# Cross-attention block: the gathered rows of q and k moved to three of every seven partitions, the mask rows placed between them

## The chip, the core and the metric

The kernel runs on one core of one Trainium2 chip. The metric is the time of one execution on the device in microseconds (us). Before the change it is 783.61 us, the median of 3 runs (782.18 to 784.01). The profile is of one more execution, which took 780.9 us, of which 779.0 us lie between its first and its last instruction (the span).

## The reference, cut to what matters

```
x: 32 x 256 x 256, ctx: 32 x 77 x 256, mask: 32 x 256 x 77 (True: this key is hidden)
xq  = layer_norm(x, qn_w, qn_b);   c = layer_norm(ctx, cn_w, cn_b)
q   = xq @ q_w                     -> 16 heads of 16
k,v = c @ kv_w                     -> 16 heads of 16 each
attn = q k^T / 4;  attn = where(mask, -3.4e38, attn);  attn = softmax(attn)
x = x + (attn v) @ proj_w + proj_b
x = x + gelu(layer_norm(x, n2_w, n2_b) @ fc1_w + fc1_b) @ fc2_w + fc2_b      (hidden: 1024)
```

All of it is in float32.

## The kernel before, in words

The 32 batches are worked in 16 pairs. A function `body(j, ...)` on every engine works pair j: attention scores, softmax and projection of pair j, the MLP's first matrix of pair j, the second one of pair j - 1, and, mixed in, the preparation of pair j + 1 (normalised and transposed inputs, k, q, v, row maxima). The code is written in Bass: each engine has its own instruction stream in the order in which it is written, and streams meet only at semaphores. A stream that waits holds up all that is written behind it. Before the first body stands a prologue, in which weights are loaded and split and pair 0 is prepared.

Products keep float32 accuracy by splitting each operand in a high and a low part (`_hi`, `_lo`) and adding three products. For the scores this is done in one matmul per head: the contraction runs over the partitions of `QM` (q side) and `KM` (k side), which hold, before the change, these rows: 77 rows of the mask (partitions 0 to 76; on the k side a diagonal of minus 2^100, so that a hidden key is pushed down), then 48 rows, three for each of the 16 dimensions of a head (q high, q low, q high against k high, k high, k low; partitions 77 to 124, term a of dimension d at 77 + 3d + a), and two rows for the shift by the row maximum. `QR` and `KR` are the same for the row maxima: 77 mask rows, then 48 rows that hold three heads, 16 rows each.

q and k come out of the projections with (head, dimension) on the partitions, and the rows above need the dimension on the partitions and the head in the free direction. They go by way of memory outside the core: `store_q_part` and `store_k_part` write `q_hi`, `q_lo`, `k_hi`, `k_lo` to `qd` and `kd`, and `gather_q_for_maxima`, `gather_k_for_maxima`, `gather_q_for_scores`, `gather_k_for_scores` (in the prologue `first_q_for_maxima` and `first_q_for_scores`) read them back, one run of 512 tokens for each head and dimension (2 KB, 1 KB in the prologue), in an order written out on SP's queue. The mask rows are written by engines, as copies of the uint8 tile `mask_u8` to all heads: `QR`'s by POOL (`mask_rows_for_maxima`), `QM`'s by ACT in four parts (`mask_for_scores`, in the prologue `first_mask_for_scores`). Before the change the mask copies (partitions 0 to 76) and the gathers (77 to 124) touch different partitions, and neither waits for the other; the gathers for scores wait for the last scores of the pair before (`s_mm`).

Two chains matter for the text below. The maxima of a pair need q stored, gathered into `QR` and landed (`qr_loaded`). In body j ACT's `high_o` (L627) waits until the stores of q of pair j + 1 have landed (`q_stored`), since `oT_hi` lies where `q_hi` lay; POOL's `low_o` (L518) follows it, and TensorE's `project` follows that. Where TensorE would have nothing to do the kernel issues matmuls whose results nobody reads (`keep_warm`, L1200): 13 of them ahead of the first scores of pair 0, 8 ahead of its projection.

Of the kernel before, what the change touches and what calls it, by code (L numbers as in the profile page):

```python
# [9 lines left out]
def xattn_block(nc, x, ctx, maskT, vec_columns, q_w, kv_w, proj_rows, proj_b, fc1_w, fc2_w, fc2_b, out):  # L10
# [16 lines left out]
    NB = 2  # L27
# [13 lines left out]
    RROWS = QROWS + M  # L41
    RBANKS = TT * RG // 2
# [6 lines left out]
    with es:  # L49
# [28 lines left out]
        mask_u8 = sb("mask_u8", [M, NB, N], maskT.dtype)  # L78
# [32 lines left out]
        with ExitStack() as before_g:  # L111
            def raw(name, k, n):
                return before_g.enter_context(nc.sbuf_tensor(name, [P, k, n], F32))
            raw_w1, raw_w2 = raw("raw_w1", KC, HID), raw("raw_w2", HC, C)
            raw_q, raw_kv, raw_p = raw("raw_q", KC, C), raw("raw_kv", KC, 2 * C), raw("raw_p", G, C)
            pat_m, pat_r = raw("pat_m", 1, MX), raw("pat_r", 1, MX)
            count = raw("count", 1, MX)
            bv_in = raw("bv_in", KC, MX)
# [116 lines left out]
        QM_LOADS, QR_LOADS, K_STORES, Q_STORES = 6 * 16, 6 * 16, 2 * 16, 4 * 16  # L235
# [26 lines left out]

        def gather_k_for_maxima(eng, j):
            if not isinstance(j, int) or j > 0:
                eng.wait_ge(k_stored, k_stores(j + 1))
            for_max = KR[M:RROWS].bitcast(F32).rearrange("p h b m -> p h (b m)")
# [33 lines left out]
        def _(sp):  # L300
# [38 lines left out]
            def gather_q_for_maxima(j):  # L339
                sp.wait_ge(q_stored, q_stores(j + 1))  # L340
                sp.dma_start(QR[M:RROWS, 0:RG - 1].bitcast(F32),
                             qd[0, 0:(RG - 1) * QROWS].rearrange("(g r) n -> r g n", r=QROWS)).then_inc(qr_loaded, 16)
                sp.dma_start(QR[M:RROWS, RG - 1].bitcast(F32), qd[0, H * D - QROWS:]).then_inc(qr_loaded, 16)

            def first_q_for_maxima(b, done):
                toks = slice(b * N, (b + 1) * N)
                sp.dma_start(QR[M:RROWS, 0:RG - 1, toks].bitcast(F32),
                             qd[0, 0:(RG - 1) * QROWS, toks].rearrange("(g r) n -> r g n", r=QROWS)).then_inc(done, 16)
                sp.dma_start(QR[M:RROWS, RG - 1, toks].bitcast(F32), qd[0, H * D - QROWS:, toks]).then_inc(done, 16)

# [48 lines left out]
            spread_first_shift(sp, 0)  # L399
            first_q_for_scores(1, (0, 1, 2), qm_late)  # L400
# [4 lines left out]
            def body(j, par, mlp, prep, ahead):  # L405
# [3 lines left out]
                if prep:  # L409
# [26 lines left out]
        def _(pool):  # L436
# [4 lines left out]
            pool.memset(pat_m[:], 0.0).then_inc(patterns, 1)  # L441
            pool.memset(pat_r[:], 0.0).then_inc(patterns, 1)
# [3 lines left out]
            pool.wait_ge(patterns, 2)  # L446
            pool.affine_select(out=pat_m[:, 0, 0:M], in_=pat_m[:, 0, 0:M], compare_op=ALU.not_equal, fill=-BIG, base=0,
                               pattern=[[-1, M]], channel_multiplier=1).then_inc(patterns, 1)
            pool.affine_select(out=pat_r[:, 0, 0:M], in_=pat_r[:, 0, 0:M], compare_op=ALU.not_equal, fill=-BIG, base=0,
                               pattern=[[-1, M]], channel_multiplier=1).then_inc(patterns, 1)  # L450
            pool.affine_select(out=pat_m[:, 0, M:MX], in_=pat_m[:, 0, M:MX], compare_op=ALU.not_equal, fill=-BIG, base=-ALIVE,
                               pattern=[[0, 1]], channel_multiplier=1).then_inc(patterns, 1)
            pool.wait_ge(patterns, 5)
            pool.affine_select(out=pat_m[:, 0, 0:M], in_=pat_m[:, 0, 0:M], compare_op=ALU.not_equal, fill=1.0, base=-SHIFT,
# [42 lines left out]
            def mask_rows_for_maxima(j):  # L497
# [4 lines left out]
                pool.tensor_copy(QR[0:M], mask_u8[:].rearrange("p b n -> p (b n)").unsqueeze(1).to_broadcast([M, RG, TN])).then_inc(mask_max, 1)  # L502
# [48 lines left out]
        def _(act):  # L551
# [19 lines left out]
            def score_patterns(heads):  # L571
                act.wait_ge(patterns, 6)
                act.activation(KM[:, heads].rearrange("p h b m -> p (h b) m"),
                               pat_m[0:SROWS].to_broadcast([SROWS, (H // 2) * NB, MX]), ACT.Copy).then_inc(pat_done, 1)

            def first_mask_for_scores(b, done):
                for n in range(MASK_PARTS):
                    heads = slice(n * (H // MASK_PARTS), (n + 1) * (H // MASK_PARTS))
                    act.activation(QM[0:M, heads, b * N:(b + 1) * N], mask_u8[:, b].unsqueeze(1).to_broadcast([M, H // MASK_PARTS, N]),
# [49 lines left out]
            def mask_for_maxima(j):  # L629
                act.wait_ge(mask_loaded, 16 * (j + 1))  # L630
                act.wait_ge(r_mm, RBANKS * j)
                act.activation(QR[0:M], mask_u8[:].rearrange("p b n -> p (b n)").unsqueeze(1).to_broadcast([M, RG, TN]),
# [779 lines left out]
```

## Time and profile before

| | us |
|---|---|
| median of 3 runs | 783.61 (782.18 to 784.01) |
| the profiled execution | 780.9 |
| its span | 779.0 |
| TensorE busy in it | 755.7 (97%) |
| VectorE busy | 600.8 (77%) |
| ScalarE busy | 525.2 (67%) |
| GpSimd busy | 225.4 (29%) |

PE is TensorE, DVE VectorE, ACT ScalarE, POOL GpSimd, SPq the queue on which SyncE issues transfers. The page divides the span in 40 slices of 19.5 us and gives for each how busy the 16 DMA engines were; a body takes 45 to 46 us, so a pattern of the slices repeats some two and a half slices later. A busy DMA engine is one that has a packet under way, however slowly that packet moves, so its share and the GB/s beside it have to be read together.

### The profile page before, as it was taken

To read this page: it belongs to the slowest core of one execution; us is meant where nothing else is said; L and a number is where in the kernel's file an instruction comes from. 1 tells how busy PE (TensorE), PEld (TensorE's weight loads), DVE (VectorE), ACT (ScalarE), POOL (GpSimd) and SP (SyncE) were. 2 spreads that over 40 slices of the span, in tenths; PEclk is the share of its full clock that TensorE was granted. 3 is DMA by queue.
4 is the path that set the end of the run, shared out by engine and by line. 5 is a ranking of instruction groups with operands and counts; after the bars stand their busy time and mean duration, and the time that the engine had idled before them with its cause. 6 is when DMAs were issued, how large, how long until landed. Compare 5 with 4: busy or idle time off the path is not lost.

```text
span 779.0 us, 17095 instructions
## 1 busy us (share of the span) xinstructions
PE 755.7 (97%) x5647; PEld 636.6 (82%) x5647; DVE 600.8 (77%) x1376; ACT 525.2 (67%) x776; POOL 225.4 (29%) x217
## 2 busy tenths in 40 slices
PE   8796999999999999999999999999999999999998
PEld 7665788797988879798887979888797988879687
DVE  6777778788887888788787888878787888867453
ACT  5755776767677676767767676776767677676732
POOL 3153240423324042332404233240423324041230
PEclk9899999999999999999999999999999999999999
DMA  7999486694948759494875949487594948649100
GB/s 254 173 170 135 93 157 110 156 125 124 140 114 160 113 151 127 130 135 109 161 113 151 127 132 135 107 161 113 152 127 133 137 104 162 112 115 130 32 28 28
DMA packets 90869, 99.93 MB, mean 128 GB/s; under 512 B 8854, under 2 KB 66166, under 8 KB 90838
## 3 DMA queue, kind: packets, MB, share of 16 engines
q1 hardware_dynamic: 90134, 98.83, 68.0%
q10 hardware_dynamic: 704, 0.69, 0.3%
q8 instruction: 18, 0.29, 0.2%
q14 instruction: 13, 0.11, 0.1%
HBM read 68.18 MB, written 30.28 MB: 126 GB/s over the span
## 4 chain that ended last, share of the span: by engine, by line
PE 81%; DMA 7%; DVE 3%; ACT 3%; issue 3%; SPq 1%; ACTq 0%; POOL 0%; DVEq 0%; POOLq 0%
PE A L1042 25%; PE F L1042 14%; PE ST L1126 8%; PE A L1135 7%; PE F L1180 7%; PE F L1181 6%; PE F L1182 6%; PE ST L1096 3%; DMA QR<-qd 3%; PE A L1151 2%; PE A L1096 1%; DMA kd<-k_lo 1%; ACT probs L620 1%; ACT L714 1%; DMA qd<-q_lo 1%
## 5 line engine op out<-in xcount | busy, mean ns | idle before, releaser
L620 ACT ACTIVATE probs<-ST 78x512 f32<-78x512 f32 x256 | 137.5, 587 | 51.0 <-PE ST L1126 46.8
L1180 PE MATMUL F<-w_hi,g_hi 128*128 128x256 f32 x480 | 138.4, 288 | 0.0
L1181 PE MATMUL F<-w_lo,g_hi 128*128 128x256 f32 x480 | 134.3, 280 | 0.0
L1182 PE MATMUL F<-w_hi,g_lo 128*128 128x256 f32 x480 | 134.2, 280 | 0.0
L720 DVE TENSOR_TENSOR g_lo<-g_f,g_hi 128x512 fp32r<-128x512 f32 x128 | 88.2, 689 | 33.2 <-ACT g_hi L654 30.7
L640 ACT ACTIVATE QM<-mask_u 77x2048 fp32r<-77x2048 uint8 x60 | 111.2, 1901 | 0.0
L1126 PE MATMUL ST<-QM,KM 127*78 127x256 f32 x512 | 94.6, 296 | 4.5 <-ACT probs L620 2.2
L1180 PEld LDWEIGHTS F<-w_hi,g_hi 128*128 128x128 f32 x480 | 90.4, 188 | 6.2 <-issue 6.2
L1126 PEld LDWEIGHTS ST<-QM,KM 127*78 127x78 f32 x512 | 59.0, 146 | 39.0 <-ACT probs L620 30.6
L1181 PEld LDWEIGHTS F<-w_lo,g_hi 128*128 128x128 f32 x480 | 90.7, 189 | 0.0
L1182 PEld LDWEIGHTS F<-w_hi,g_lo 128*128 128x128 f32 x480 | 90.2, 188 | 0.0
L501 POOL TENSOR_TENSOR pool_carrier<-eps 128x1 f32<-128x1 f32 x15 | 2.9, 193 | 274.0 <-DVE g_hi L851 269.1
L518 POOL TENSOR_TENSOR oT_lo<-g_f,oT_hi 128x512 fp32r<-128x512 f32 x32 | 41.6, 1299 | 138.3 <-ACT oT_hi L627 138.3
L645 ACT ACTIVATE xT_hi<-A 128x512 fp32r<-128x512 f32 x32 | 17.4, 595 | 88.8 <-PE A L1151 88.8
L791 DVE TENSOR_REDUCE shift<-ST 128x6 f32<-128x462 f32 (+1 forms) x120 | 63.3, 569 | 16.8 <-PE ST L1096 15.4
L1135 PE MATMUL A<-probs,V 78*32 78x256 f32 x1024 | 68.7, 385 | 0.4 <-ACT probs L620 0.4
L652 ACT ACTIVATE g_f<-F,bias 128x512 f32<-128x512 f32 x64 | 44.1, 689 | 34.0 <-issue 20.1
L808 DVE STREAM_TRANSPOSE o_tok<-A 128x512 f32<-128x512 f32 x64 | 43.1, 693 | 20.3 <-PE A L1135 20.3
L652 ACT ACTIVATE g_f<-A,bias 128x512 f32<-128x512 f32 x64 | 44.1, 689 | 19.6 <-PE A L1042 14.3
L1042 PE MATMUL F<-xT_hi,w_hi 128*128 128x512 f32 x128 | 52.5, 410 | 0.3 <-DVE xT_lo L720 0.3
L1042 PE MATMUL A<-xT_hi,w_hi 128*128 128x512 f32 x128 | 51.8, 405 | 0.0
L720 DVE TENSOR_TENSOR xT_lo<-A,xT_hi 128x512 fp32r<-128x512 f32 x64 | 42.7, 688 | 11.7 <-ACT xT_hi L645 10.7
(188 smaller groups left out, 1916.0 us busy)
## 6 DMA issues: line engine op xcount, KB each, us to landing
QM<-qd SPq DMA_DIRECT2D x45, 512.0 KB, 14.9
xa<-in_x SPq DMA_DIRECT2D x16, 512.0 KB, 4.0
qd<-q_hi SPq DMA_DIRECT2D x32, 256.0 KB, 2.1
xin<-in_x SPq DMA_DIRECT2D x16, 512.0 KB, 5.6
qd<-q_lo SPq DMA_DIRECT2D x30, 256.0 KB, 2.0
out<-xin SPq DMA_DIRECT2D x30, 256.0 KB, 7.6
KM<-kd SPq DMA_DIRECT2D x48, 156.0 KB, 6.9
QR<-qd SPq DMA_DIRECT2D x15, 480.0 KB, 5.4
```

The lines of the kernel that those rows point to most:

```text
L620: act.activation(probs[:, quad % NSLOT, 2 * (p % 2):2 * (p % 2) + 2], ST[p % 2][0:MX].rearrange("p (h n) -> p h n", n=N), ACT.Exp, scale=S ...
L640: act.activation(QM[0:M, heads], mask_u8[:].rearrange("p b n -> p (b n)").unsqueeze(1).to_broadcast([M, H // MASK_PARTS, TN]), ACT.Copy).t ...
L652: act.activation(g_f[k % 2][:], FC1[k % 4][:], ACT.Gelu, bias=b1).then_inc(gelu_done, 1)
L720: return dve.tensor_tensor(dst, src, hi.bitcast(F32), ALU.subtract)
L791: dve.tensor_reduce(shift[:, 6 * c:6 * c + n, t], max_bank(r)[:, 0:n * MX].rearrange("p (h m) -> p h m", m=MX)[:, :, 0:M], X, ALU.max).the ...
L808: dve.transpose(o_tok[:, qq].rearrange("p n e -> p (n e)"), A[2 * b + qq][:]).then_inc(o_tok_done, 1)
L1042: last = pe.matmul(dst, a, b, start=(n == 0), stop=(n == 3 * len(terms) - 1))
L1126: last = pe.matmul(ST[p % 2][0:MX, i * N:(i + 1) * N], KM[:, h, b], QM[:, h, b * N:(b + 1) * N], start=True, stop=True)
L1135: last = pe.matmul(A[2 * b + qq][32 * i:32 * (i + 1), g * N:(g + 1) * N], V[:, b, 4 * q + i], probs[:, quad % NSLOT, i], start=True, stop= ...
L1180: pe.matmul(dst, g_hi[:, k, tok], w2_hi[:, k], start=(k == 0), stop=False)
L1181: pe.matmul(dst, g_hi[:, k, tok], w2_lo[:, k], start=False, stop=False)
L1182: last = pe.matmul(dst, g_lo[:, k, tok], w2_hi[:, k], start=False, stop=(k == HC - 1))
```

## The change

The 48 gathered rows no longer lie side by side. Term a of dimension d lies at partition 7d + a (`term_rows`), that is on partitions 0, 1, 2, 7, 8, 9, ... 105, 106, 107. The first 64 mask rows lie on the four partitions between (7i + 3 to 7i + 6), the last 13 on partitions 112 to 124. For `QR` and `KR` the row 7d + a now holds dimension d of head 3g + a, so each gather goes to 16 partitions.

Since mask rows and gathered rows now interleave, the mask copy writes all 125 partitions. The host lays the mask out in 125 rows, with zeros where the gathered rows will be, `mask_u8` and its load have 125 rows, and every gather waits until the mask copy under it is done: the gathers for maxima wait for `mask_max`, those for scores for `mask_qk`. The gather for scores is cut in two halves of 8 heads; the second is issued behind the first half of the output's store. The patterns of `KM` and `KR` are one tile `pat` instead of two. In the prologue ACT writes the first batch's mask rows of `QM` earlier, in pieces between other steps. The 13 `keep_warm` matmuls ahead of the first scores become 2.

```diff
@@ sizes
-        mask_u8 = sb("mask_u8", [M, NB, N], maskT.dtype)
+        mask_u8 = sb("mask_u8", [RROWS, NB, N], maskT.dtype)
+        def term_rows(a):
+            return slice(a, a + STEP * (D - 1) + 1, STEP)          # STEP = 7
@@ gather_k_for_maxima
-            for a in range(3):
-                eng.dma_start(for_max[a * D:(a + 1) * D, a:H - 1:3], per_head[:, a:H - 1:3]).then_inc(qr_loaded, 16)
-            eng.dma_start(for_max[2 * D:, H - 1:H], per_head[:, H - 1:H]).then_inc(qr_loaded, 16)
+            for a in range(3):
+                eng.dma_start(KR[term_rows(a), a:H:3]..., per_head[:, a:H:3]).then_inc(qr_loaded, 16)
@@ gather_k_for_scores
-                eng.dma_start(KM[M + a:SHIFT:3].bitcast(F32).rearrange("p h b m -> p h (b m)"),
+                eng.dma_start(KM[term_rows(a)].bitcast(F32).rearrange("p h b m -> p h (b m)"),
@@ gather_q_for_maxima
                 sp.wait_ge(q_stored, q_stores(j + 1))
-                sp.dma_start(QR[M:RROWS, 0:RG - 1].bitcast(F32),
-                             qd[0, 0:(RG - 1) * QROWS].rearrange("(g r) n -> r g n", r=QROWS)).then_inc(qr_loaded, 16)
-                sp.dma_start(QR[M:RROWS, RG - 1].bitcast(F32), qd[0, H * D - QROWS:]).then_inc(qr_loaded, 16)
+                sp.wait_ge(mask_max, j + 1)
+                per_head = qd[0].rearrange("(h d) n -> d h n", d=D)
+                for a in range(3):
+                    sp.dma_start(QR[term_rows(a), 0:(H - a + 2) // 3].bitcast(F32), per_head[:, a:H:3]).then_inc(qr_loaded, 16)
@@ gather_q_for_scores
-            def gather_q_for_scores(j):
-                sp.wait_ge(s_mm, PB * j)
+            def gather_q_for_scores(j, half):
+                sp.wait_ge(mask_qk, MASK_PARTS * j + (half + 1) * MASK_PARTS // 2)
+                heads = slice(half * H // 2, (half + 1) * H // 2)
                 for a, part in enumerate((0, 1, 0)):
-                    sp.dma_start(QM[M + a:SHIFT:3].bitcast(F32),
-                                 qd[part].rearrange("(h d) n -> d h n", d=D)).then_inc(qm_loaded, 16)
+                    sp.dma_start(QM[term_rows(a), heads].bitcast(F32),
+                                 qd[part].rearrange("(h d) n -> d h n", d=D)[:, heads]).then_inc(qm_loaded, 16)
@@ SyncE, body
-                    gather_q_for_scores(j + 1)
+                    gather_q_for_scores(j + 1, 0)
                 if mlp:
                     store(j - 1, 1 - par, 0)
+                if prep:
+                    gather_q_for_scores(j + 1, 1)
@@ GpSimd, body
-                pool.tensor_copy(QR[0:M], mask_u8[:]...to_broadcast([M, RG, TN])).then_inc(mask_max, 1)
+                pool.tensor_copy(QR[0:RROWS], mask_u8[:]...to_broadcast([RROWS, RG, TN])).then_inc(mask_max, 1)
@@ ScalarE, prologue
             mask_for_maxima(0)
+            first_mask_for_scores(0, mask_first, (0, 1))
             qkv_weights_high()
             score_patterns(slice(0, H // 2))
             first_cT_high()
+            first_mask_for_scores(0, mask_first, (2,))
             first_xT_high(1)
             first_xT_high(0)
+            first_mask_for_scores(0, mask_first, (3,))
...
-            first_mask_for_scores(0, mask_first)
+            first_mask_for_scores(1, mask_qk)
             for n in range(4, 8):
                 mlp_weight_high(n)
             first_shift_rows(0)
-            first_mask_for_scores(1, mask_qk)
             first_shift_rows(1)
@@ TensorE, body
                 if not mlp:
-                    keep_warm(F[0], 13)
+                    keep_warm(F[0], 2)
@@ host
+    rows = _np.where(key < 64, 7 * (key // 4) + 3 + key % 4, key + 48)
+    laid_out['mask_BxSxS2_bk0'] = _np.zeros((m.shape[0], 125, m.shape[1]), m.dtype)
+    laid_out['mask_BxSxS2_bk0'][:, rows] = m.transpose(0, 2, 1)
```

How the rows of the instruction streams move is shown at two places. The first is ACT's prologue. Before (QM gets its mask rows from `mask_u` behind the weights' high parts `w_hi`, first batch then second):

```order
L632 ACTIVATE QR<-mask_u 77x3072
L561 ACTIVATE kvw_hi<-raw_kv,columns 128x512 x2
L561 ACTIVATE qw_hi<-raw_q,columns 128x256 x2
L573 ACTIVATE KM<-pat_m 127x1248
L565 ACTIVATE cT_hi<-A 128x312
L569 ACTIVATE xT_hi<-A 128x512 x2
L603 ACTIVATE k_hi<-A,bias 128x2x77 x2
...
L595 ACTIVATE w_hi<-raw_w,columns 128x512 x2
L579 ACTIVATE QM<-mask_u 77x4x256 x4
L597 ACTIVATE w_hi<-raw_w 128x512 x4
L584 ACTIVATE o_tok<-A 64x128
L579 ACTIVATE QM<-mask_u 77x4x256 x4
```

The same engine and place with the change:

```order
L647 ACTIVATE QR<-mask_u 125x3072
L594 ACTIVATE QM<-mask_u 125x4x256 x2
L576 ACTIVATE kvw_hi<-raw_kv,columns 128x512 x2
L576 ACTIVATE qw_hi<-raw_q,columns 128x256 x2
L588 ACTIVATE KM<-pat 127x1248
L580 ACTIVATE cT_hi<-A 128x312
L594 ACTIVATE QM<-mask_u 125x4x256
L584 ACTIVATE xT_hi<-A 128x512 x2
L594 ACTIVATE QM<-mask_u 125x4x256
L618 ACTIVATE k_hi<-A,bias 128x2x77 x2
...
L594 ACTIVATE QM<-mask_u 125x4x256 x4
L612 ACTIVATE w_hi<-raw_w 128x512 x4
```

Two mask copies of the first batch now stand ahead of the weights, one ahead of `xT_hi` and one ahead of `k_hi`; those of the second batch have taken the place that the first batch's had.

The second place is SP's queue in body 0 from the stores of q to the mask's load (`QR`, `KM` and `QM` are gathered, `qd<-q_lo` is the last store). Before:

```order
L284 DMA qd<-q_lo 128x512 [waits q_lo_done]
L341 DMA QR<-qd 48x5x512 [waits q_stored]
L343 DMA QR<-qd 48x512
L276 DMA KM<-kd 16x16x156 [waits s_mm]
L276 DMA KM<-kd 16x16x156 x2
L360 DMA QM<-qd 16x16x512 [waits s_mm]
L360 DMA QM<-qd 16x16x512 x2
L327 DMA mask_u<-in_mask_BxSxS_bk 77x2x256 [waits mask_max,mask_qk]
```

With the change:

```order
L292 DMA qd<-q_lo 128x512 [waits q_lo_done]
L352 DMA QR<-qd 16x6x512 [waits mask_max,q_stored]
L352 DMA QR<-qd 16x5x512 x2
L284 DMA KM<-kd 16x16x156 [waits s_mm]
L284 DMA KM<-kd 16x16x156 x2
L370 DMA QM<-qd 16x8x512 [waits mask_qk]
L370 DMA QM<-qd 16x8x512 x2
L370 DMA QM<-qd 16x8x512 [waits mask_qk]
L370 DMA QM<-qd 16x8x512 x2
L335 DMA mask_u<-in_mask_BxSxS_bk 125x2x256 [waits mask_max,mask_qk]
```

Three gathers into `QR` stand where two stood, six into `QM` where three stood, the last three behind a wait for all of ACT's mask copies. From body 1 on the first half of the output's store stands between the two groups of three.

## Rows read from the trace of the kernel before

**Rows 1.** The page: the span, and busy time of each engine.

```profile
span 779.0 us, 17095 instructions
PE 755.7 (97%) x5647; PEld 636.6 (82%) x5647; DVE 600.8 (77%) x1376; ACT 525.2 (67%) x776; POOL 225.4 (29%) x217
```

**Rows 2.** Timeline of PE: start, us, instruction, in brackets idle time before and releaser.

```profile
8.85 1.02 PE L1189 MATMUL ST<-columns,raw_q 128*128 128x1 f32 x8 [1.00 <-DMA raw_q<-in_L_xattn_q_w]
...
29.06 1.20 PE L1096 MATMUL ST<-KR,QR 125*128 125x234 f32 x4 [2.91 <-DMA QR<-qd]
...
39.77 3.26 PE L1200 MATMUL F<-kvw_hi 128*128 128x512 f32 x13
42.86 0.63 PE L1126 MATMUL ST<-QM,KM 127*78 127x256 f32 x4
...
61.77 0.36 PE L1042 MATMUL A<-pw_hi,oT_hi 128*128 128x256 f32 x1 [1.94 <-POOL oT_lo L518]
...
65.93 0.72 PE L1096 MATMUL ST<-KR,QR 125*128 125x234 f32 x4 [2.49 <-DMA QR<-qd]
...
74.66 1.09 PE L1151 MATMUL A<-ident,o_tok 128*128 128x128 f32 x8 [1.71 <-DVE shift L791]
...
111.54 0.71 PE L1096 MATMUL ST<-KR,QR 125*128 125x234 f32 x4 [0.54 <-DMA QR<-qd]
...
202.68 0.71 PE L1096 MATMUL ST<-KR,QR 125*128 125x234 f32 x4 [0.43 <-DMA QR<-qd]
```

**Rows 3.** Windows: bounds, length, busy PE PEld DVE ACT POOL, clock, DMA share, GB/s.

```profile
10.00:12.00 2.00, 2.00 (x16) 1.85 (x17) 1.45 (x5) 2.00 (x4) 0.04 (x1) 1.00 1.07 385
32.00:34.00 2.00, 2.00 (x11) 1.67 (x10) 1.93 (x7) 0.26 (x2) 0.00 (x0) 0.71 1.18 123
68.00:70.00 2.00, 2.00 (x9) 1.81 (x9) 1.35 (x3) 1.03 (x1) 0.00 (x0) 0.50 1.07 135
272.00:317.00 45.00, 44.83 (x344) 38.02 (x343) 36.78 (x85) 31.83 (x47) 13.51 (x12) 1.00 0.72 133
288.00:290.00 2.00, 2.00 (x25) 1.27 (x24) 1.11 (x3) 2.00 (x3) 0.98 (x1) 1.00 0.98 204
```

**Rows 4.** The page's DMA issues: KB each, median us from issue to landing.

```profile
QM<-qd SPq DMA_DIRECT2D x45, 512.0 KB, 14.9
...
KR<-kd SPq DMA_DIRECT2D x48, 48.8 KB, 2.0
...
QR<-qd SPq DMA_DIRECT2D x15, 96.0 KB, 5.8
```

**Rows 5.** Timeline of SyncE's queue: gathers into QR, prologue and body 5.

```profile
24.52 0.45 SPq L349 DMA_DIRECT2D QR<-qd  x1
...
287.14 0.45 SPq L343 DMA_DIRECT2D QR<-qd  x1
```

**Rows 6.** Matmuls of the maxima in body 5: ns min/median/max, first and last start.

```profile
L1096 PE MATMUL ST<-KR,QR x16: 201/275/343, 293.4 to 307.1; 125*128 125x234 f32 x13, 125*128 125x78 f32 x3
```

**Rows 7.** Timeline of DVE in body 0.

```profile
51.87 0.75 DVE L726 BATCH_NORM_STATS2 stats<-cn 77x6 f32<-77x256 f32 x2 [2.30 <-DMA cn<-in_ctx]
...
55.76 0.72 DVE L776 SCALAR_TENSOR_TENSOR q_lo<-F,bias,q_hi 128x512 fp32r<-128x512 f32 x1
...
68.62 0.69 DVE L826 TENSOR_TENSOR xin<-A,xin 128x512 f32<-128x512 f32 x1 [0.91 <-PE A L1042]
```

**Rows 8.** Timeline of ACT: first mask copies, high_o of body 0, mask copies of body 5.

```profile
24.42 3.88 ACT L579 ACTIVATE QM<-mask_u 77x1024 fp32r<-77x1024 uint8 x4
...
59.64 0.63 ACT L627 ACTIVATE oT_hi<-g_f 128x512 fp32r<-128x512 f32 x1 [2.57 <-DMA qd<-q_lo]
...
292.43 5.50 ACT L640 ACTIVATE QM<-mask_u 77x2048 fp32r<-77x2048 uint8 x3
```

**Rows 9.** Timeline of POOL: the mask copy into QR in body 0.

```profile
50.00 2.75 POOL L502 CAST QR<-mask_u 77x3072 fp32r<-77x3072 uint8 x1
```

**Rows 10.** DMA queue 1 from 0 to 5 us: packets, MB, share of 16 engines.

```profile
q1 hardware_dynamic: 795, 0.69, 48.6%
```

More of the change, by code:

```diff
@@ L41, in xattn_block @@
     RROWS = QROWS + M
+    STEP = 7
+    SPREAD = 4 * D
     RBANKS = TT * RG // 2
@@ L261, in pairs_of, with qm_loads @@
             body(PAIRS - 1, 1, True, False, False)
+        def term_rows(a):
+            return slice(a, a + STEP * (D - 1) + 1, STEP)
+        def qm_loads(n):
+            return QM_LOADS * n - 3 * 16
         def gather_k_for_maxima(eng, j):
@@ L389, in _ @@
             sp.wait_ge(first_q_stored, G * 16)
+            sp.wait_ge(mask_max, 1)
             first_q_for_maxima(0, qr_loaded)
@@ L393, in _ @@
             gather_k_for_scores(sp, 0, (0, 1))
+            sp.wait_ge(mask_first, MASK_PARTS)
             first_q_for_scores(0, (0, 2), qm_loaded)
@@ L399, in _ @@
             spread_first_shift(sp, 0)
+            sp.wait_ge(mask_qk, MASK_PARTS)
             first_q_for_scores(1, (0, 1, 2), qm_late)
@@ L445, in _ @@
                                pattern=[[-1, P]], channel_multiplier=1).then_inc(first_consts, 1)
[L446 to L451, printed above, removed]
-                               pattern=[[0, 1]], channel_multiplier=1).then_inc(patterns, 1)
-            pool.wait_ge(patterns, 5)
-            pool.affine_select(out=pat_m[:, 0, 0:M], in_=pat_m[:, 0, 0:M], compare_op=ALU.not_equal, fill=1.0, base=-SHIFT,
+            pool.wait_ge(patterns, 1)
+            pool.affine_select(out=pat[:, 0, M:MX], in_=pat[:, 0, M:MX], compare_op=ALU.not_equal, fill=-BIG, base=-ALIVE,
+                               pattern=[[0, 1]], channel_multiplier=1).then_inc(patterns, 1)
+            pool.affine_select(out=pat[:, 0, SPREAD:M], in_=pat[:, 0, SPREAD:M], compare_op=ALU.not_equal, fill=-BIG,
+                               base=-STEP * D, pattern=[[-1, M - SPREAD]], channel_multiplier=1).then_inc(patterns, 1)
+            for r in range(3, STEP):
+                pool.affine_select(out=pat[:, 0, 0:SPREAD], in_=pat[:, 0, 0:SPREAD], compare_op=ALU.not_equal, fill=-BIG,
+                                   base=21 - 3 * r, pattern=[[STEP, SPREAD]], channel_multiplier=-4).then_inc(patterns, 1)
+                pool.wait_ge(patterns, 1 + 2 + r - 2)
+            pool.affine_select(out=pat[:, 0, 0:M], in_=pat[:, 0, 0:M], compare_op=ALU.not_equal, fill=1.0, base=-SHIFT,
                                pattern=[[0, M]], channel_multiplier=1).then_inc(patterns, 1)
@@ L571, in score_patterns, with first_mask_for_scores @@
             def score_patterns(heads):
-                act.wait_ge(patterns, 6)
+                act.wait_ge(patterns, 8)
                 act.activation(KM[:, heads].rearrange("p h b m -> p (h b) m"),
-                               pat_m[0:SROWS].to_broadcast([SROWS, (H // 2) * NB, MX]), ACT.Copy).then_inc(pat_done, 1)
-            def first_mask_for_scores(b, done):
-                for n in range(MASK_PARTS):
+                               pat[0:SROWS].to_broadcast([SROWS, (H // 2) * NB, MX]), ACT.Copy).then_inc(pat_done, 1)
+            def first_mask_for_scores(b, done, parts=range(MASK_PARTS)):
+                for n in parts:
                     heads = slice(n * (H // MASK_PARTS), (n + 1) * (H // MASK_PARTS))
-                    act.activation(QM[0:M, heads, b * N:(b + 1) * N], mask_u8[:, b].unsqueeze(1).to_broadcast([M, H // MASK_PARTS, N]),
+                    act.activation(QM[0:RROWS, heads, b * N:(b + 1) * N], mask_u8[:, b].unsqueeze(1).to_broadcast([RROWS, H // MASK_PARTS, N]),
                                    ACT.Copy).then_inc(done, 1)
@@ L936, in _ @@
             first_xT_low(0)
-            dve.wait_ge(patterns, 6)
-            dve.tensor_copy(KR[:].rearrange("p h b m -> p (h b) m"), pat_r[0:RROWS].to_broadcast([RROWS, H * NB, MX])).then_inc(kr_pattern, 1)
+            dve.wait_ge(patterns, 8)
+            dve.tensor_copy(KR[:].rearrange("p h b m -> p (h b) m"), pat[0:RROWS].to_broadcast([RROWS, H * NB, MX])).then_inc(kr_pattern, 1)
             dve.wait_ge(consts, CONSTS)
@@ L1087, in maxima @@
                 if isinstance(j, int) and j == 0 and r == RBANKS // 2:
-                    pe.wait_ge(qr_late, 2 * 16)
+                    pe.wait_ge(qr_late, 3 * 16)
                 if r == 0:
@@ L1395 @@
         'ctx_1024': _np.asarray(inputs['ctx_1024']),
-        'mask_BxSxS2_bk0': _np.asarray(inputs['mask_BxSxS2_bk0']).transpose(0, 2, 1),
+        'mask_BxSxS2_bk0': None,
         'vectors': _np.concatenate([_np.asarray(inputs[n]) for n in _VECTORS]).reshape(-1, 128).T,
     }
+    m = _np.asarray(inputs['mask_BxSxS2_bk0'])
+    key = _np.arange(m.shape[2])
+    rows = _np.where(key < 64, 7 * (key // 4) + 3 + key % 4, key + 48)
+    laid_out['mask_BxSxS2_bk0'] = _np.zeros((m.shape[0], 125, m.shape[1]), m.dtype)
+    laid_out['mask_BxSxS2_bk0'][:, rows] = m.transpose(0, 2, 1)
     for name in _PLAIN:
```

27 lines of the change are left out of this document (13 added, 14 removed).

## The prediction

> **What bounds the kernel now.** I read the page's busy times first, then every idle gap in PE's timeline, then what released each gap, and only then the transfers. TensorE is busy for 755.7 of 779.0 us [rows 1]. In a body of the loop nothing is left to take away: in 272 to 317 us it is busy for 44.83 of 45.00 us, at full clock [rows 3]. So a change of transfers can move time only where PE really waits. PE's timeline has such places at the start: 2.91 us ahead of the first maxima (a gather into `QR`), 1.94 us ahead of the projection of pair 0 (POOL's `oT_lo`), 2.49 us ahead of the maxima of pair 1 (`QR` again), 1.71 us ahead of the transposes in body 0 (DVE's row maxima), and later two short ones, 0.54 and 0.43 us, both for `QR`, in bodies 1 and 3 [rows 2]. Between them stand 13 matmuls of no use, 39.77 to 42.86 us [rows 2].
>
> Behind the gaps in body 0 stands one backlog. Right after the prologue's gathers the DMA engines are more than fully busy (share 1.18) but move 123 GB/s; at 68 us, with the gathers of body 0 under way, it is 1.07 and 135 GB/s. The weights at 10 to 12 us go at 385 GB/s with the same share [rows 3]. The engines are thus busy at a third of their pace while they gather to 16 partitions each. A reader is to follow what that does: DVE waits 2.30 us for `cn`, queued behind the gathers, so `q_lo` comes at 55.76 us [rows 7]; it is stored, and `high_o` on ACT waits 2.57 us for that store, until 59.64 us [rows 8]; POOL and `project` follow at 61.77; the gather into `QR` needs the same store and lets PE go on at 65.93 [rows 2]. The idle time also brings the clock down to 0.50 at 68 us [rows 3].
>
> **The change part by part.** *The rate of the gathers.* No row shows a gather to partitions seven apart. From below it is bounded by the present 123 to 135 GB/s, from above by the 385 GB/s of loads to 128 partitions [rows 3]. The nearest row is 288 to 290 us, where the gather into `QR` (48 partitions) begins: 204 GB/s [rows 3]. I take 200. [...]
>
> *The 11 matmuls taken away.* 3.09 us for 13 [rows 2], so 11 are 2.6 us. They cover the landing of `QM`. The six first-batch gathers for `QM` and `KM` carry 3 x 256 and 3 x 156 KB, 1.24 MB, issued up to about 30.5 us; at 200 GB/s they have landed by some 34 us, at 123 by some 38 to 39. The scores would start at about 40.2 us, so the cover isn't needed: gain 2.6 us.
>
> *The first maxima.* Before, the second gather is issued at 24.52 and PE goes on at 29.06 [rows 2, 5]. Now there are three for each batch, each about 0.45 us of issue [rows 5], and ACT's mask copy of 3.88 / 4 = 0.97 us [rows 8] stands ahead of `xT_hi`, half of it hidden by DVE's other work, so q is 0.45 us later. The last of the three issues starts at 24.16 + 0.45 + 0.9 = 25.5 us. From issue to landing takes 2.0 us for a small gather and 5.8 us beside others [rows 4]; with 2.7 us PE starts at 28.2, a gain of 0.85 us. The pieces ahead of the weights (2 x 0.97 us) lie in ACT's wait for them. Against the gain goes the mask's load, second in SP's queue: 250 runs of 256 bytes instead of 154. A packet takes 0.486 x 16 x 5 us / 795 = 49 ns of an engine [rows 10]. Spread evenly, 96 more packets cost 0.3 us; all on one engine, 4.7 us. The load of `raw_q`, for which PE waits at 8.85 us [rows 2], stands behind it, and so does all of the prologue. I take 0.7 us. Net gain 0.15 us.
>
> *Body 0.* With the backlog gone by 42 us, DVE doesn't wait for `cn`. PE reaches the attention work 2.6 us sooner; `q_lo` is then bound by its own product and comes at about 51 us instead of 55.76, its store lands at 54, before `high_o` needs it. The projection then starts right behind the eight warm matmuls, near 57.2 instead of 61.77 us. `QR` is issued at 54.0, the last piece at 54.9, and lands near 58.8, as the first projection ends. POOL's mask copy, for which this gather now waits, begins at 50.00 and takes 2.75 us [rows 9], so it is no bound. The second projection follows POOL's second `oT_lo`, 60.1 us, and ends at 61.6, at full clock. From there DVE leads: its addition came at 68.62, the transposes at 74.66 [rows 2, 7], 6.0 us later; this stays, so they start at 67.65. All together 7.0 us, 4.4 beyond the matmuls. Each step was taken at its best; I take three quarters of it, 3.3 us.
>
> *The loop.* Nothing is removed, and what is added must stay hidden. The mask copies write 125 partitions instead of 77 with the same elements in each, so 5.50 us for three on ACT and 2.75 on POOL stay [rows 8, 9]. The gather for maxima is issued at 287.14 us [rows 5], long after POOL's copy. The second half of `QM`'s gather waits for ACT until 292.43 + 5.50 = 297.93 us [rows 8]; queued behind it are the mask's load and the second half of the output's store, which was due at 303. At 200 GB/s `QM` is complete by about 303, 15 us ahead of its scores. In bodies 1 and 3 a faster `QR` takes 0.97 us of waits away [rows 2].
>
> **Sum.** 2.6 + 0.15 + 3.3 + 1.0 = 7.0 us. The profiled execution took 780.9 us (span 779.0, 1.9 around it) and would take 773.9. The median of the runs shown is 2.7 us above it, so I forecast 783.6 - 7.0 = 776.6 us.
>
> **The rivals.** *The gathers are no faster.* If the pace is set by reading rows 32 KB apart from memory, partitions change nothing. For it speaks that `QR`'s gather, which reads runs of neighbouring rows, goes at 204 GB/s; against it that it also writes to more partitions. The backlog stays, DVE waits for `cn` until 51.87 us as now, and the 2.6 us of matmuls turn into waiting there: 783 us.
>
> *The gather into `QR` becomes the wait of every body.* This is the slow side. It now has the form of `QM`'s gathers, 16 partitions, and one issue of 0.45 us more. At 131 GB/s 512 KB take 3.9 us, where 576 KB took 2.8 at 204; with the issue it lands 1.5 us later. Before, the gather issued at 287.14 takes 5.8 us [rows 4, 5], until 292.9, and the maxima begin at 293.4 [rows 6], a slack of 0.5 us. Beyond that each of 14 bodies waits 1.0 us, the two that already wait 0.5 us more: 15 us slower, less 3 us from the start, 795 us. With only part of the 1.5 us it begins at 786. It decides when the last gather lands more than 6.3 us after 287.14.
>
> *The mask's load holds up the prologue.* Here the forecast holds but pays 3 us at the front instead of 0.7, and body 0 gives half of its 4.4 us: 783.6 - 2.6 + 1.5 - 2.2 - 1.0 = 779.3, say 780 us. [...]
>
> **How the numbers follow.** The forecast has 0.62, its own range 773 to 779. The held-up prologue has 0.14, gathers no faster 0.13, `QR` late in every body 0.11. The range of 773 to 784 leaves out the last and a twentieth below. A measurement of this kernel can tell about 0.3%, 2.35 us, from no change, so faster means below 781.3 and slower above 785.9. Faster: 0.62 and 0.13 of the held-up prologue, 0.75. Same: 0.01 and 0.13, 0.14. Slower: 0.11.
>
> **What would show it.** In the profile after: `QM` gathers that land in under 10 us instead of 14.9 [rows 4], and windows with them above 180 GB/s; scores of pair 0 from about 40 us; no wait of DVE for `cn` in body 0; `project` near 57 us and the transposes near 68 instead of 74.66 us; no clock of 0.50 around them; bodies of 45.5 us as before. If `raw_q` lands over 1 us later than before, the mask's load costs what I feared. If PE waits for `QR` in the loop, the forecast is wrong, and if the bodies themselves become shorter, then TensorE was not the bound that its busy time says.

## The result, and the profile after

The changed kernel takes 775.03 us (774.02 to 777.65, 4 runs), the kernel before 783.56 us (782.18 to 784.01, 4 runs) on the same chip: ratio 0.9913, 95% interval 0.9885 to 0.9942. Timed again with more executions it took 776.42 against 783.03. The forecast was 776.6 us. The sum was right; the term for the first maxima and the one for body 0 were not, and the reason given for the matmuls was wrong.

The profiled execution of the changed kernel took 777.65 us, the slowest of its four, and that of before 780.9, near its fastest. Differences between the two profiles are therefore smaller than the one between the medians. First the page: span and busy times, the gathers' queue, and their issues (KB each, median us from issue to landing).

```profile
span 775.9 us, 17176 instructions
...
PE 757.5 (98%) x5636; PEld 637.9 (82%) x5636; DVE 602.6 (78%) x1376; ACT 525.3 (68%) x776; POOL 226.5 (29%) x219
...
q1 hardware_dynamic: 91766, 98.18, 42.8%
...
QM<-qd SPq DMA_DIRECT2D x96, 256.0 KB, 4.0
```

TensorE is busy for 1.8 us more than before [rows 1], although it has 11 matmuls less to do; what fell is its idle time in the span, from 23.3 to 18.4 us. The same 98 MB keep the 16 engines busy for 42.8% of the span where before the page had 68.0%. A gather into `QM` lands after 4.0 us; its halves are half as large as before, but 14.9 us is far more than twice that [rows 4]. Next the windows that answer to [rows 3], with 34 to 38 and 70 to 75 us besides (bounds, length, busy PE PEld DVE ACT POOL, clock, DMA share, GB/s).

```profile
32.00:34.00 2.00, 2.00 (x11) 2.00 (x11) 2.00 (x5) 0.09 (x1) 0.00 (x0) 0.50 0.75 180
34.00:36.00 2.00, 2.00 (x8) 1.80 (x8) 1.93 (x8) 0.03 (x1) 0.00 (x0) 0.50 1.05 263
36.00:38.00 2.00, 1.87 (x10) 1.39 (x9) 2.00 (x5) 0.24 (x1) 0.00 (x0) 0.86 1.15 216
68.00:70.00 2.00, 0.96 (x4) 0.52 (x4) 1.96 (x6) 0.00 (x0) 0.38 (x1) 1.00 0.63 180
70.00:75.00 5.00, 3.77 (x21) 3.77 (x22) 2.56 (x5) 2.34 (x3) 0.00 (x0) 0.66 0.34 102
272.00:317.00 45.00, 44.82 (x344) 38.19 (x345) 36.62 (x85) 31.58 (x47) 13.17 (x13) 1.00 0.44 133
```

With the DMA engines fully busy, 34 to 38 us, the gathers go at 263 and 216 GB/s where it was 123 with a share of 1.18 [rows 3]. The two windows with 180 GB/s have shares of 0.75 and 0.63: there the engines had too little to do, and 180 is no pace of a gather. The loop's bodies move as many bytes as before with a share of 0.44 for 0.72, and TensorE is as busy as it was. The next fence is the timeline of PE after, the places that answer to [rows 2] (start, us, instruction, in brackets the idle time before it and its releaser).

```profile
9.87 1.02 PE L1206 MATMUL ST<-columns,raw_q 128*128 128x1 f32 x8 [2.04 <-DMA raw_q<-in_L_xattn_q_w]
...
31.11 1.20 PE L1113 MATMUL ST<-KR,QR 125*128 125x234 f32 x4 [0.69 <-DMA QR<-qd]
...
42.37 0.63 PE L1143 MATMUL ST<-QM,KM 127*78 127x256 f32 x4
...
59.99 0.36 PE L1059 MATMUL A<-pw_hi,oT_hi 128*128 128x256 f32 x1 [0.28 <-POOL oT_lo L533]
...
71.23 1.97 PE L1168 MATMUL A<-ident,o_tok 128*128 128x128 f32 x8 [1.84 <-DVE shift L808]
...
87.12 0.43 PE L1067 MATMUL A<-ident,cn 77*128 77x77 f32 x4
```

The reader is to see four things. The prologue is later than before: by 1.02 us at `raw_q`, by 2.05 at the first maxima. The scores of pair 0 start 0.49 us earlier all the same, at 42.37 us where the forecast had 40. The projection starts 1.78 us earlier, the transposes 3.43. Of that 1.3 us are lost again by 87.12 us, where body 1 begins, in a stretch at a granted clock of 0.66; before, body 1 began at 89.24. The two waits for `QR` in the loop [rows 2] are gone. From the start of body 1 to the end of the span are 689.8 us before and 688.8 after.

On DVE, in body 0, the wait for `cn` is gone and `q_lo` comes earlier than the 55.76 us of [rows 7], though one operation was stretched beside POOL's mask copy (first the two engines' rows, then `q_lo`).

```profile
48.08 2.78 DVE L883 SCALAR_TENSOR_TENSOR w_lo<-raw_w,columns,w_hi 128x512 fp32r<-128x512 f32 x1
...
47.58 2.74 POOL L517 CAST QR<-mask_u 125x3072 fp32r<-125x3072 uint8 x1
...
53.96 0.71 DVE L793 SCALAR_TENSOR_TENSOR q_lo<-F,bias,q_hi 128x512 fp32r<-128x512 f32 x1
```

The copies into 125 partitions take what they took into 77: 2.74 us on POOL [rows 9], and on ACT four copies of one batch 3.88 us [rows 8].

### The profile page after: what moved, and what is told of

The parts are those of the page before. It is cut to its first block, busy times and chain, and to the rows that moved or that the text cites. A ratio compares the mean times of both kernels' runs of the same rounds, so it can differ in the third digit from the quotient of the medians.

```text
span 775.9 us, 17176 instructions
## 1 busy us (share of the span) xinstructions
PE 757.5 (98%) x5636; PEld 637.9 (82%) x5636; DVE 602.6 (78%) x1376; ACT 525.3 (68%) x776; POOL 226.5 (29%) x219
## 3 DMA queue, kind: packets, MB, share of 16 engines
q1 hardware_dynamic: 91766, 98.18, 42.8%
## 4 chain that ended last, share of the span: by engine, by line
PE 86%; issue 4%; ACT 3%; DMA 2%; DVE 2%; POOL 2%; SPq 1%; ACTq 0%; DVEq 0%; POOLq 0%
PE A L1059 26%; PE F L1059 14%; PE ST L1143 9%; PE A L1152 8%; PE F L1197 7%; PE F L1198 6%; PE F L1199 6%; PE ST L1113 3%; PE A L1168 2%; PE A L1113 1%; ACT L731 1%; ACT probs L635 1%; DMA raw_q<-in_L_xattn_q_w 1%; DVE shift L910 1%; DMA qd<-q_hi 1%
## 5 line engine op out<-in xcount | busy, mean ns | idle before, releaser
L655 ACT ACTIVATE QM<-mask_u 125x2048 fp32r<-125x2048 uint8 x60 | 111.2, 1901 | 0.0
L825 DVE STREAM_TRANSPOSE o_tok<-A 128x512 f32<-128x512 f32 x64 | 43.2, 693 | 20.3 <-PE A L1152 20.3
L737 DVE TENSOR_TENSOR xT_lo<-A,xT_hi 128x512 fp32r<-128x512 f32 x64 | 42.8, 689 | 14.0 <-ACT xT_hi L660 11.9
L522 POOL TENSOR_TENSOR xin<-xin,projb 128x1024 f32<-128x1024 f32 x16 | 38.6, 2411 | 46.6 <-DVE g_lo L737 46.6
```

Of the source, the lines that this page charges most:

```text
L655: act.activation(QM[0:RROWS, heads], mask_u8[:].rearrange("p b n -> p (b n)").unsqueeze(1).to_broadcast([RROWS, H // MASK_PARTS, TN]), ACT ...
L737: return dve.tensor_tensor(dst, src, hi.bitcast(F32), ALU.subtract)
L825: dve.transpose(o_tok[:, qq].rearrange("p n e -> p (n e)"), A[2 * b + qq][:]).then_inc(o_tok_done, 1)
```

## The experiments

**The two kernels again.** Nothing is edited. This gives the spread, and a second profile of each.

> The kernel before, unchanged, profiled and timed again. Its first profile (780.9 us) was faster than each of its timed executions (782.2 to 784.0), and that of the changed kernel (777.65) slower than all of its others (774.0 to 775.1), so the traces show 3.3 us of the 8.5 us. Theory A (the number of bodies in which TensorE waits for the gather into QR differs between executions, since the gather lands about when the maxima begin): 782 to 784 us, and in a profile as slow as that more than 2 waits for QR in the loop, 0.3 to 3 us in total. Rival B (it is the clock in the prologue): the same number of waits, and a lower clock or more idle time before 75 us.

> The changed kernel, unchanged, profiled and timed again. In its first profile TensorE idled 2.04 us for raw_q, the clock then fell (0.77 in 10 to 15 us) and again at 70 to 75 us (0.66). Theory A: 775 us, and in a profile of about 775 us one of the two falls of the clock is absent or shorter, the maxima of pair 0 begin up to 2 us before 31.1; the loop has no wait for QR in either. Rival B (the loop differs): the prologue is the same and the bodies are shorter than 45.4 us.

Before: 781.96 us (778.53 to 786.53, 12 runs), ratio 0.9996 [0.9976, 1.0017]. After: 776.42 us (774.67 to 777.26, 6 runs), ratio 0.9919 [0.9893, 0.9945]. The second profile of before had its maxima 0.7 us earlier, and showed on PE what the first had hidden:

```profile
39.08 3.22 PE L1200 MATMUL F<-kvw_hi 128*128 128x512 f32 x13
42.88 0.67 PE L1126 MATMUL ST<-QM,KM 127*78 127x256 f32 x4 [0.58 <-DMA QM<-o_tok]
```

PE does its 13 warm matmuls and then still waits 0.58 us for `QM`. So their cover was in full use, against what the prediction said. The releaser `QM<-o_tok` names the transfer that came last. It isn't a gather: it is the two rows for the shift of the first batch, which the scores need as well. They were issued at 33.35 us behind the gathers. By the semaphores in the trace the gathers of the first batch had landed at 40.49 us, these two rows at 42.74 us. In the first profile it is 41.42 and 42.57 us, and with the change 39.06 and 40.24 us, 2.1 us ahead of the scores.

The two profiles don't settle what was asked of the spread. That of before caught an execution as fast as the first (780.85 us, two waits for `QR` in the loop, 0.8 us in all), that of after again its slowest (777.26 us), with the same clocks of 0.77 at 10 to 15 us and 0.66 at 70 to 75 us.

The executions also differ by the clock that they were granted. Mean times by the execution's mean clock, of the 59 executions of before that were timed beside the other runs: 0.985 784.28, 0.987 784.49, 0.989 783.55, 0.991 782.75, 0.993 781.09, 0.996 779.29 us. After, of its ten: 0.989 777.45, 0.991 776.68, 0.993 775.23, 0.996 774.87 us. At equal clock the two kernels differ by 4.4 to 6.1 us, the medians by 6.6 here and by 8.5 in the first result. The changed kernel was at 0.993 or above in 6 of 10 executions, before in 15 of 59. The clock is no outside condition: it is low where the kernel itself waits (in the changed kernel 0.66 at 70 to 75 us with PE busy for 3.77 of 5.00 us; 1.00 in the last kernel below, where PE is busy throughout), so a part of the gain may well come by it, and no run here separates the two.

The two kernels again, the rows put back and the first run of a mask in 128 rows were made on one chip, the other seven runs on another. Before measured 783.03 us on the one and 782.79 and 782.78 us on the other, so times of this section can be set side by side to about 0.3 us.

**The rows put back.** Everything as changed, but the gathered rows stand on every third partition from 77 on again.

```diff
-            return slice(a, a + STEP * (D - 1) + 1, STEP)
+            return slice(M + a, M + a + 3 * (D - 1) + 1, 3)
```

(The patterns and the mask's rows are moved to fit.)

> The changed kernel with the gathered rows back on partitions 77 to 124, term a of dimension d at 77 + 3d + a, and the mask rows on 0 to 76; the number, size, order and waits of the transfers and the copies of 125 rows stay as changed. Theory (the partitions written set the pace of the gathers): gathers into QM take over 8 us to land instead of 4.0, the DMA engines move 120 to 145 GB/s with a share above 1 again, the waits of body 0 come back and TensorE waits for QR in most bodies of the loop: 785 us or more (783 to 796). Rival (reading from memory in smaller pieces, or the cut in halves, brought the pace): the gathers land in 4 to 5 us as in the changed kernel, 775 us.

786.41 us (784.07 to 790.72), ratio 1.0059 [1.0037, 1.0081]: slower than before, and 10.0 us slower than the changed kernel. The same number of packets takes 62.1% instead of 42.8%. The page's line, a window, and the waits of PE:

```profile
q1 hardware_dynamic: 91766, 98.18, 62.1%
...
QM<-qd SPq DMA_DIRECT2D x96, 256.0 KB, 7.1
```

```profile
34.00:36.00 2.00, 1.99 (x11) 1.62 (x10) 1.93 (x7) 0.26 (x1) 0.00 (x0) 0.76 1.14 145
68.00:70.00 2.00, 0.24 (x3) 0.04 (x1) 1.64 (x6) 2.00 (x3) 1.67 (x3) 1.00 1.14 128
```

```profile
46.23 1.11 PE L1144 MATMUL ST<-QM,KM 127*78 127x256 f32 x4 [3.75 <-DMA QM<-o_tok]
...
78.85 1.57 PE L1169 MATMUL A<-ident,o_tok 128*128 128x128 f32 x8 [1.84 <-DVE shift L809]
```

The partitions that are written set the rate: with shares above 1 it is 128 to 145 GB/s with the old rows and 216 to 263 with the new ones, from the same addresses by the same issues. That disposes of the rival "the gathers are no faster". Two expectations were missed: the gathers into `QM` took 7.1 us and not over 8, and the loop waited for `QR` in two bodies, for 0.75 and 0.24 us, not in most.

This kernel also shows what the rest of the change is worth by itself. It takes 786.41 us, and the kernel before with nothing but the mask's load changed takes 786.76 (below). So the smaller pieces, the new order of the queue and of ACT's copies, and the 11 matmuls taken away bring nothing while the rows stand on their old partitions.

**The warm matmuls, without and with the rows.** First the kernel before with 2 in place of 13, then the changed kernel with 13 in place of 2.

```diff
-                    keep_warm(F[0], 13)
+                    keep_warm(F[0], 2)
```

> The kernel before with 2 warm matmuls in place of 13 ahead of the first scores, rows and mask as before. By the prediction's sum (11 matmuls of 0.24 us = 2.6 us, cover not needed) it would be faster by 2.6 us: about 780.5. The rival, formed after the first run of before again: its tensor engine, when the maxima began 0.7 us earlier, already waited 0.58 us for the gathered QM behind the 13 matmuls, so the matmuls only fill a wait for a gather that the old rows make slow; then the wait for QM grows by what the matmuls gave up, and the time stays at 782 to 783.5 (gain 0 to 0.5 us).

> The changed kernel with 13 warm matmuls in place of 2, all else as changed. If the scores' rows have long landed with the new rows, the 11 matmuls cost their full 2.6 us: about 778.5 against 776. If they only fill a wait there too, no difference: 776. In the trace the first scores would begin 2.3 to 2.6 us later after the maxima's end, with no wait for QM behind them.

Before with 2: 782.99 us (781.86 to 785.23, 12 runs) against 782.79, ratio 1.0004 [0.9990, 1.0018]. Nothing is gained, as the rival had it. PE's timeline has the matmuls' time as a wait, again for the two rows of the shift:

```profile
39.69 0.72 PE L1200 MATMUL F<-kvw_hi 128*128 128x512 f32 x2
43.33 0.89 PE L1126 MATMUL ST<-QM,KM 127*78 127x256 f32 x4 [2.91 <-DMA QM<-o_tok]
```

After with 13: 779.66 us (775.35 to 784.41, 10 runs), ratio 0.9954 [0.9934, 0.9973], 3.2 us more than the changed kernel, where about 2.6 was expected; the matmuls themselves, by their time in the timeline, are 2.6 and the rest lies within the spread. The scores follow them without a wait:

```profile
45.05 3.26 PE L1217 MATMUL F<-kvw_hi 128*128 128x512 f32 x13
48.15 0.64 PE L1143 MATMUL ST<-QM,KM 127*78 127x256 f32 x4
```

So the same edit is worth nothing with the old rows and its full time with the new ones.

**The mask's load by itself.** The kernel before, with its mask in 125 rows, of which the 48 last are zeros and are not read.

```diff
-        mask_u8 = sb("mask_u8", [M, NB, N], maskT.dtype)
+        mask_u8 = sb("mask_u8", [RROWS, NB, N], maskT.dtype)
```

> The kernel before with its mask loaded as 125 rows of which the 48 last are zeros and are not read: the price of the load alone. Theory: the mask's load holds the loads queued behind it, raw_q waits about 1 us longer at 10 us as in the changed kernel, and the time is 1 to 2.5 us longer, 784 to 786. Rival: the raw_q wait comes from something else of the change (a later issue), and neither the wait nor the time moves: 783.

786.76 us (783.90 to 789.93, 10 runs), ratio 1.0050 [1.0030, 1.0070]: 4.0 us slower, more than the 1 to 2.5 expected. In its timeline of PE everything is later from the first load that stands behind the mask's:

```profile
10.44 1.02 PE L1189 MATMUL ST<-columns,raw_q 128*128 128x1 f32 x8 [2.31 <-DMA raw_q<-in_L_xattn_q_w]
...
32.79 1.21 PE L1096 MATMUL ST<-KR,QR 125*128 125x234 f32 x4 [1.88 <-DMA QR<-qd]
...
66.89 0.35 PE L1042 MATMUL A<-pw_hi,oT_hi 128*128 128x256 f32 x1 [3.05 <-POOL oT_lo L518]
...
80.84 1.34 PE L1151 MATMUL A<-ident,o_tok 128*128 128x128 f32 x8 [1.71 <-DVE shift L791]
```

`raw_q` is 1.6 us later than in [rows 2], the first maxima 3.7. Between the two, 2.1 us more are lost, and there lie stretches with a lower clock:

```profile
10.00:15.00 5.00, 4.57 (x28) 4.17 (x29) 3.34 (x12) 3.70 (x6) 1.33 (x2) 0.83 0.73 249
15.00:20.00 5.00, 4.90 (x29) 4.39 (x28) 3.92 (x7) 1.81 (x5) 0.00 (x0) 0.83 0.37 127
```

In the profile of before both have 1.00. The changed kernel has 0.77 and 0.89, that with 13 warm matmuls 0.61 and 0.71, although the two are the same program up to 40 us.

**The mask in 128 rows.** The changed kernel with three more rows in the mask's tile and in its tensor.

```diff
-        mask_u8 = sb("mask_u8", [RROWS, NB, N], maskT.dtype)
+        mask_u8 = sb("mask_u8", [P, NB, N], maskT.dtype)
```

> The changed kernel with the mask laid out and loaded in 128 rows instead of 125 (three more of zeros, never read). Theory (the load of 125 rows runs on few engines and holds up what is queued behind it): although it is larger, xa and raw_q land about 1 us sooner, TensorE idles about 1 us instead of 2.04 for raw_q, the clock does not fall at 12 us, and the maxima of pair 0 begin 1 to 2.5 us sooner: 773 us (771.5 to 774.5). Rival (the bytes or packets of the load count, not how it is spread): the same or slightly later, 775 us.

> The changed kernel with the mask in 128 rows once more, on the same chip as the two above: 775 (773.4 to 777.2 before). It is there to tell whether its 1.4 us less than the changed kernel, and the two variants' difference from it, are more than the spread of the executions.

774.97 us (773.37 to 777.16, 6 runs), ratio 0.9909 [0.9881, 0.9936], and again 775.67 us (774.34 to 777.95, 6 runs), ratio 0.9916 [0.9901, 0.9932]. The 771.5 to 774.5 expected of the first were not reached. That is 0.8 to 1.5 us under the changed kernel's 776.42, with intervals that overlap, so a gain isn't shown by the times. The traces do show `raw_q` earlier, though more bytes are loaded; the rows of the first run's PE:

```profile
28.50 1.20 PE L1113 MATMUL ST<-KR,QR 125*128 125x234 f32 x4 [1.16 <-DMA QR<-qd]
...
68.81 1.76 PE L1168 MATMUL A<-ident,o_tok 128*128 128x128 f32 x8 [1.85 <-DVE shift L808]
```

PE began with `raw_q` at 8.55 and 9.06 us in these two profiles, and at 8.89, 9.42 and 8.73 in the three below that have 128 rows too; at 9.41 to 10.44 in the five with 125 rows, and at 8.41 to 8.85 in the three with 77. The page of the first 5 us has the time from issue to landing of `raw_q`, in this order: before (77 rows), before with 125, changed (125), changed with 128.

```profile
raw_q<-in_L_xattn_q_w SPq DMA_DIRECT2D x1, 256.0 KB, 6.1
...
raw_q<-in_L_xattn_q_w SPq DMA_DIRECT2D x1, 256.0 KB, 7.7
...
raw_q<-in_L_xattn_q_w SPq DMA_DIRECT2D x1, 256.0 KB, 7.1
...
raw_q<-in_L_xattn_q_w SPq DMA_DIRECT2D x1, 256.0 KB, 5.6
```

So it isn't the bytes of the mask that hold `raw_q` up: 128 rows are more bytes than 125 and `raw_q` lands sooner. The thirteen profiles together have it so too: 5.6 to 6.1 us in the three with 77 rows, 6.6 to 7.7 in the five with 125, 5.6 to 6.5 in the five with 128. The traces' semaphore records set the same load apart: that of the mask's load rises in 12 steps with 77 rows, in 6 with 125 and in 16 with 128. Why `raw_q` comes late behind the 125 rows was not shown; no row here tells which engines took the load.

**Warm matmuls where the clock fell, and a later copy.** On top of the 128 rows: one warm matmul between the columns of the fc1 bias, 5 ahead of the first batch's second projection half, 7 ahead of the transposes of body 0.

```diff
+                    if m < HC - 1:
+                        keep_warm_on_spare(1)
...
+                if not mlp:
+                    keep_warm(F[0], 5)
...
+                if not mlp:
+                    keep_warm(F[0], 7)
```

> The changed kernel with the mask in 128 rows and, besides, one warm matmul between the columns of the fc1 bias in the prologue, 5 ahead of the first batch's second projection half and 7 ahead of the transposes of body 0, where the tensor engine stood idle and its granted clock had fallen to 0.50 (25 to 34 us and 69 to 72 us). Theory: the clock is what these waits cost beyond their own length; fewer and shorter stretches at 0.50, 1 to 2.5 us less than the 128 rows alone (774.97): about 773. Rival: the warm matmuls come at the waits' end and push the work behind them, or the clock falls all the same: 775 to 777.

The next kernel has, on top of the 128 rows and without these matmuls, parts 2 and 3 of the first mask copy behind the store of `k_lo`; the last one has both edits.

```diff
-            first_mask_for_scores(0, mask_first, (2,))
...
-            first_mask_for_scores(0, mask_first, (3,))
...
+            first_mask_for_scores(0, mask_first, (2, 3))
             proj_weight_high()
```

> The changed kernel with the mask in 128 rows, and parts 2 and 3 of the first batch's mask for the scores copied by the scalar engine behind the store of k_lo instead of between cT_hi, xT_hi and k_hi. In the trace of the 128 rows alone the tensor engine waited 0.73 us at 16.38 us for xT_lo, behind two copies of 1.06 us. Theory: that wait goes, the maxima begin no later than 28.5 us, and the time is that of the 128 rows alone less 0 to 0.7 us: 774.3 to 775. Rival: the two copies stand before the weights then, the store of q_lo leaves 2 us later, and the time is equal or 1 us more: 775 to 776.

> The kernel with later parts, and the warm matmuls in the fc1 bias, ahead of the first batch's second projection half and ahead of the transposes of body 0 besides. Theory: both small gains add, no stretch at a granted clock of 0.50 in the first 80 us, about 773. Rival: the warm matmuls cost as much as the clock gives back (their kernel measured 774.10, the 128 rows alone 774.97): 774 to 775.

Warm matmuls: 774.10 us (774.04 to 776.08, 6 runs), ratio 0.9895 [0.9877, 0.9913]; the 773 expected was not reached. Later parts: 776.09 (773.94 to 778.58), 0.9908 [0.9891, 0.9924], beside 775.67 for the 128 rows alone, so nothing, as the rival had it. The wait for `xT_lo` that it was to remove was gone, but the profiled execution had a clock of 0.57 at 10 to 15 us and its maxima at 31.85. Both: 774.01 us (773.74 to 774.70, 5 runs), 0.9889 [0.9875, 0.9903], as its rival had it. It has the lowest median of the study, but the warm matmuls alone are within 0.1 us of it; it lies 2.4 us under the changed kernel, and the two intervals overlap. In its profile the stretches that stood at 0.50 to 0.66 are at full clock, while that at 10 to 15 us has 0.70:

```profile
25.00:30.00 5.00, 5.00 (x35) 4.58 (x34) 1.62 (x11) 5.00 (x7) 1.52 (x2) 1.00 0.52 145
...
70.00:75.00 5.00, 5.00 (x37) 4.65 (x36) 2.85 (x5) 3.28 (x6) 0.00 (x0) 1.00 0.07 11
```

What they bring is steadiness. Every one of the five executions of this kernel had a mean clock of 0.997 or more, and all lie within 1.0 us. The clock isn't all of it: with the warm matmuls alone five executions had 1.000, and one of these took 776.08 us where the others took 774.04 to 774.11. The 128 rows alone reach 774.08 us in the mean of three executions at 0.996, and 777.16 in one at 0.989. The reading that fits is that the added matmuls gain nothing in a good execution and take the bad ones away.

## Why the prediction came out right, and where it did not

*The rate.* I took 200 GB/s between 123 and 385; with the engines fully busy the windows have 216 to 263. The step held, on the low side, and the rows put back show that the placement is its cause.

*The 11 matmuls, 2.6 us.* The term is right in size: 3.2 us between the kernel with 13 and that with 2. Its reason was wrong. "At 123 by some 38 to 39 [us] ... so the cover isn't needed" failed in two ways. With the old rows the gathers of the first batch landed at 41.4 us before and at 41.25 us in the kernel with 2. And the scores also wait for the two rows of the shift, which the prediction doesn't name: issued at 34 us behind those gathers, they landed at 42.6 and 43.2 us. So the matmuls covered a real wait, and only the new rows make them free to go; with the old rows the term is 0.

*The first maxima, 0.15 us earlier.* This is the step that failed in sign. They came 2.05 us later (1.82 between the second profiles). I had 0.7 us for the mask's load and 0.85 of gain against it; the load alone costs 4.0 us in the kernel before. `raw_q` is only 1.0 to 1.6 us later; most of the rest goes with the lower clock behind that wait. From `raw_q` to the columns of the fc1 bias PE needs 12.65 us before, and 14.04 in the changed kernel at clocks of 0.77 and 0.89. With 128 rows and otherwise the same program up to there it needs 12.96 and 12.97 us in the two profiles at 1.00, and 13.74 in that with warm matmuls, at 0.70 and 0.96. PE has no wait over 0.3 us in this stretch of the changed kernel, so about 1.1 of the 1.4 us go with the clock. The rival of the held-up prologue has the front right: 3 us of loss, an estimate of mine, less the 0.85 of gain is 2.15 us. Its sum has 1.5 in that place, with 2.15 it comes to 779.95, and it had body 0 give too little.

*Body 0, 3.3 us beyond the matmuls.* From the second group of scores to the transposes: 30.72 us before (43.94 to 74.66), 27.78 after (43.45 to 71.23), 2.9 us less. The chain went as written: no wait for `cn`, `q_lo` earlier (53.96 us, where I had 51), the projection 17.6 us behind the first scores where I had 17.0. "No clock of 0.50 around them" did not hold. From the transposes to body 1 it took 14.58 us before and 15.89 after, in the stretch with 0.66; with the clock at 1.00 the 128 rows' second profile has 14.57 (69.41 to 83.98). That is 1.3 us which the sum had left out: it counts up to the transposes, and puts nothing on the clock behind them.

*The loop, 1.0 us.* 689.8 to 688.8 us from the start of body 1 to the end of the span. No body waits for `QR`; the rival of 795 us never came near, since a gather into `QR` lands in 2.9 us and not in 7.3.

Put together from the runs, in the order mask, rows, matmuls: 782.8 + 4.0 (load in 125 rows) - 7.1 (from 786.76 to 779.66, all the rest of the change but the matmuls; by the kernel with the rows put back it is the rows that bring it) - 3.2 (matmuls) = 776.4 us. The shares hold for this order: the matmuls are worth 0 ahead of the rows, and behind them 125 rows of mask in place of 128 cost only 0.8 to 1.5 us. The forecast had 0.85 of gain and 0.7 of loss on the front, 4.3 of gain for body 0 and the loop, 2.6 for the matmuls. Load and rows were both taken too small, and the two errors cancel; that the sum was hit is in part luck.

Open is why the step from 77 to 125 rows costs 4.0 us in the kernel before, while that from 125 to 128 gives back 0.8 to 1.5 in the changed one, though `raw_q` comes back to about where it was. A kernel with old rows and a mask in 128 rows would have told it, and was not run. Open too is what makes the clock fall at 10 to 15 us in one execution and not in another. With 128 rows the window has 1.00, 1.00 and 0.70 in three profiles of the same program up to 20 us. It stood at 1.00 behind a wait of 1.33 us for `raw_q`, and at 0.57, in the kernel with later parts, behind one of 0.88.

## What to carry over

Matmuls of no use in front of a wait have a price only if what they cover has come: take them away in the same change that makes the transfer faster, and measure each alone, since one edit was worth nothing or 3.2 us by what stood beside it. Ask of a wait for all that it waits for: here two small rows queued behind the gathers ended it. A small load early in a queue is paid for by what stands behind it, with a lower clock on top (0.83 at 10 to 15 us where it was 1.00); here a mask of 125 rows in place of 77 cost 4 us of 783, and `raw_q` behind it was free of that with 128 rows. Where only the first 90 us of 780 differ, take many executions and give their clock beside the times, since the spread of the start is as large as the change.

## What the runs showed of the hardware

- A gather to 16 partitions that stand 3 apart runs at 123 to 145 GB/s (shares of the DMA engines 1.07 to 1.18), the same one to partitions 7 apart at 216 to 263 (1.05 to 1.15).
- A load of `raw_q` behind the mask's lands 5.6 to 6.1 us after its issue with a mask of 77 rows (three profiles), 6.6 to 7.7 with 125 (five), 5.6 to 6.5 with 128 (five).
- The kernel's time goes with the mean clock of the execution: 784.28 us at 0.985 and 779.29 at 0.996 for before. From body 1 on all eight profiles with the new rows need 688.5 to 688.8 us, while their spans go from 772.6 to 782.6 us: these differ by what lies ahead of body 1. The two profiles of before need 689.5 and 689.8 us, but caught executions of the same time, so they say nothing of its spread.
- A DVE operation on two operands took 2.78 us beside POOL's cast of 2.74 us, where the same one takes 0.74 alone.
- The mask copies into 125 partitions take what they take into 77: 2.74 and 2.75 us on POOL, 3.88 us for four on ACT in both.
